# Causal attention: the four value products of a batch back to back in the next step

## The diff under test

All four value products of batch b move to the head of step b+1, behind the turn of the maxima, one right behind the other. They wait once, for all four exps of their batch and for the copy of the batch before, instead of each for its own exp. The work itself, the operands and the other engines' programs stay as they are.

```diff
             def attend_a(b, r, g):
 
-                pe.wait_ge(a_exp, G * b + g + 1)
-                if g == 0 and there(b - 1):
-                    pe.wait_ge(a_copied, b)
+                if g == 0:
+                    pe.wait_ge(a_exp, G * b + G)
+                    if there(b - 1):
+                        pe.wait_ge(a_copied, b)
                 pe.matmul(ps[32 * g:32 * g + 32, PV, :], v_a[:, r % RING_A, g, :], probs_a[:, g, :],
                           start=True, stop=True).then_inc(a_pv, 1)
 
...
                 if there(b + 1):
                     turn_max_a(b + 1, r + 1)
                 if there(b - 1):
-                    attend_a(b - 1, r - 1, G - 1)
+                    for g in range(G):
+                        attend_a(b - 1, r - 1, g)
                 if there(b + 2):
                     pe.wait_ge(a_op_in[(r + 2) % RING_A], 7 * 16 * (lap_a(b + 2, r + 2) + 1))
                 for g in range(G):
...
                         score_a(b + 2, r + 2, g)
                     if there(b):
                         keyed_a(b, r, g)
-                        if g >= 1:
-                            attend_a(b, r, g - 1)
                     if there(b - 1) and g == 2:
                         turn_y_a(b - 1)
 
             causal_steps(pe, step)
-            attend_a(B - 1, B - 1, G - 1)
+            for g in range(G):
+                attend_a(B - 1, B - 1, g)
             turn_y_a(B - 1)
```

## The program it belongs to

```python
# 16 heads of 16 columns, 4 groups of keys and values, s = 128
q = jnp.einsum('bse,hed->bhsd', x, Wq) + bq[None, :, None, :]
kg = jnp.einsum('bse,ged->bgsd', x, Wk) + bk[None, :, None, :]
vg = jnp.einsum('bse,ged->bgsd', x, Wv) + bv[None, :, None, :]
k = jnp.repeat(kg, per, axis=1)
v = jnp.repeat(vg, per, axis=1)
scores = jnp.einsum('bhqd,bhkd->bhqk', q, k) * (1.0 / np.sqrt(d))
scores = jnp.where(causal[None, None, :, :], -jnp.inf, scores)
attn = jax.nn.softmax(scores, axis=-1)
out = jnp.einsum('bhqk,bhkd->bhqd', attn, v)
```

## Baseline

| | |
|---|---|
| median of 3 runs | 1365.72 us (1364.92 to 1370.22) |
| span of the profiled execution (its own time isn't listed beside it) | 1358.7 us, mean granted clock 0.814 |
| busy in that span | PE 845.5, PEld 534.5, DVE 706.7, ACT 466.7, POOL 389.4 us |
| value products of the causal stage (L866) | 128 instructions, the first starts at 476.6, the last at 605.8 us |
| in the stretch 500 to 550 us | PE busy 49.45, DVE 21.52, ACT 20.60, POOL 6.84 us; granted clock 1.00; DMA share 0.72, 157 GB/s |

### Profiler output for the unedited kernel

The page is one execution under the profiler, slowest core; times in us unless marked ns, Lnnn a source line. Parts: engine busy times, 40 slices in busy tenths (PEclk is TensorE's granted clock), DMA queues, the critical chain, the costliest instruction groups (busy, mean ns, idle before and its releaser), DMA issues.

```text
span 1358.7 us, 20839 instructions
## 1 busy us (share of the span) xinstructions
PE 845.5 (62%) x5172; PEld 534.5 (39%) x5188; DVE 706.7 (52%) x1636; ACT 466.7 (34%) x1004; POOL 389.4 (29%) x394
## 2 busy tenths in 40 slices
PE   2448888887872299985777773213877878870000
PEld 1124555444531133322655562112666767750000
DVE  5366666665624244424566545798443444436343
ACT  2315666565631034432242320000555555540000
POOL 7500000000034111110111110001655555537775
PEclk7759999999996699995999987555888998885555
DMA  3655544445245747741221210000555555673443
GB/s 107 198 69 58 59 53 51 50 49 55 30 145 200 174 110 157 163 117 45 69 64 54 85 32 31 0 0 12 151 156 156 158 166 146 147 132 112 139 136 112
DMA packets 150597, 134.06 MB, mean 99 GB/s; under 512 B 58016, under 2 KB 136384, under 8 KB 150048
## 3 DMA queue, kind: packets, MB, share of 16 engines
q1 hardware_dynamic: 136784, 99.97, 32.4%
q0 software_dynamic: 12240, 33.44, 10.8%
q10 hardware_dynamic: 1536, 0.20, 0.1%
HBM read 92.95 MB, written 40.00 MB: 98 GB/s over the span
## 4 chain that ended last, share of the span: by engine, by line
PE 35%; issue 29%; DVE 13%; DMA 9%; POOL 6%; SPq 4%; ACT 2%; DVEq 1%; POOLq 0%; ACTq 0%
PE ps L1091 6%; PE ps L1103 5%; PE ps L866 4%; DMA step_region<-y_rows,step_region 3%; PE ps L1097 3%; DMA weights_region<-in_x 3%; DVE step_region L1672 3%; PE ps L996 2%; POOL step_region L1840 1%; DVE step_region L1631 1%; DVE step_region L1630 1%; PE ps L835 1%; PE ps L857 1%; PE ps L837 1%; SPq L475 1%
## 5 line engine op out<-in xcount | busy, mean ns | idle before, releaser
L1819 POOL DMA_INDIRECT step_region<-x_d,step_region x159 | 151.4, 952 | 235.0 <-DVE step_region L1642 180.6
L1347 DVE TENSOR_REDUCE weights_region<-ps 128x2 f32<-128x512 f32 x256 | 162.9, 683 | 57.6 <-PE ps L700 57.1
L1652 DVE COPY step_region<-ps 128x256 f32<-128x256 f32 x159 | 67.5, 425 | 156.4 <-PE ps L1097 153.6
L1091 PE MATMUL ps<-step_region 128*128 128x128 f32 x636 | 114.3, 308 | 52.7 <-issue 49.5
L1150 ACT ACTIVATE weights_region<-ps 128x1024 f32<-128x1024 f32 x128 | 129.0, 1023 | 38.0 <-PE ps L740 36.7
L1091 PEld LDWEIGHTS ps<-step_region 128*128 128x128 f32 x636 | 102.7, 216 | 81.8 <-issue 64.9
L700 PE MATMUL ps<-weights_region 96*128 96x256 bf16 x512 | 93.3, 293 | 63.8 <-DMA weights_region<-in_x 48.9
L1103 PE MATMUL ps<-weights_region,step_region 128*128 x318 | 109.7, 430 | 0.2 <-DVE step_region L1659 0.2
L1840 POOL DMA_INDIRECT step_region<-y_rows,step_region x96 | 96.5, 1005 | 41.7 <-issue 25.3
L1292 ACT ACTIVATE step_region<-weights_region 128x256 f32 x159 | 65.2, 410 | 122.0 <-DVE step_region L1624 74.9
L1747 POOL TENSOR_TENSOR weights_region<-weights_region 8x256 bf16<-8x256 f32 x32 | 20.0, 626 | 286.2 <-ACT weights_region L1136 286.2
(11 more groups left out here) (215 smaller groups left out, 1512.3 us busy)
## 6 DMA issues: line engine op xcount, KB each, us to landing
y_rows<-step_region SPq DMA_DIRECT2D x159, 128.0 KB
weights_region<-in_w SPq DMA_DIRECT2D x4, 2048.0 KB, 8.1
weights_region<-in_w SPq DMA_DIRECT2D x16, 512.0 KB, 4.0
step_region<-x_d SPq DMA_DIRECT2D x16, 256.0 KB, 3.5
step_region<-in_cond SPq DMA_DIRECT2D x16, 256.0 KB, 4.1
q_parts<-weights_region SPq DMA_DIRECT2D x24, 128.0 KB, 2.5
k_parts<-weights_region SPq DMA_DIRECT2D x24, 128.0 KB, 2.3
weights_region<-q_parts SPq DMA_DIRECT2D x16, 192.0 KB
```

The costliest lines, as they stand in the source:

```text
L1091: mm = pe.matmul(ps[:, HIDDEN + r % 2, 0:128], w1_now[:, r % 2, c * 128:(c + 1) * 128], x_turned[:, r % 2, c, :], start=c == 0, stop=c == ...
L1347: dve.tensor_reduce(neg_max[:, r % RING, :, h], ps[:, h % 2, :].rearrange("p (c t) -> p c t", c=KC), AX.X, ALU.max, negate=True).then_inc( ...
L1819: pool.indirect_dma_start(x_rows[:, r % AHEAD, :], None, x2_d, bass.IndirectOffsetOnAxis(ap=tile_token[:, r % AHEAD:r % AHEAD + 1], axis=0 ...
```

## A guess before measuring

TensorE bounds the causal stage before; afterwards waits for exps and loads hold the step at 7.0 us instead of 8.2. That saves 1.2 us over about 16 steps, 19 us: 1347 us, between 1333 and 1360 us.

## Measured

Change in run time: -1.6%.

| | before | after |
|---|---|---|
| median | 1367.97 us (4 runs, 1364.92 to 1373.99) | 1342.43 us (4 runs, 1338.89 to 1348.71) |
| ratio | 1 | 0.9841, 95% interval 0.9806 to 0.9876 |
| profiled execution | span 1358.7 us | 1342.68 us, span 1340.5 us, granted clock 0.805 |

The kernel is 1.6% faster. The forecast was 1347 us, 19 us less than before.

What follows compares the result with a forecast made beforehand.

Steps and rivals of the forecast that it cites:

- The overlap of the four products: Causal stage: four value products issued back to back overlap in column groups; TensorE's work per batch falls by about 3.1 us.
- TensorE as the limit before: Causal stage before the change: TensorE is busy 49.45 of 50 us at full clock; a batch takes about 8.2 us.
- The wait for the fourth exp: Causal stage: products need all four exps, the fourth behind three ScalarE DMA issues (1.94 us); TensorE stands about 1.5 us.
- The loads as the bound of the step: Causal stage: issues (4.1 us), landing (2.6 us), rest of a step: two steps at least about 14 us, 7.0 each.
- the remark that landings may lengthen: Causal stage: the DMA engines' share rises from 0.72 to near 0.85, so loads may land later; no time given.
- The sum: Causal stage: the step falls by 8.2 - 7.0 = 1.2 us, over about 16 steps 19 us.
- The way to the other side: Causal stage: exp and load waits in sequence, lower clock: step 8.7 us, kernel about 1374 us; within 0.5% 0.11, slower 0.04.

## Afterwards

### Why the prediction was right, and which of its steps was off

**The overlap of the four products: right, and it is the main cause.** The prediction took from the first attention that value products of four column groups, issued back to back, run side by side, so that four cost about as much as one: 4.2 us down to 1.1 us. They took 1.06 us, eight instructions, where one product of two instructions had taken 1.04 us. With one tiny full-width matmul between each two products, and all else as in the changed kernel, the four took 4.2 us again and the kernel 1388.21 us, 1.65% slower than before the change instead of 1.6% faster; with the same tiny matmuls ahead of the products it kept its gain (ratio 0.9869, interval 0.9821 to 0.9917). So the gain is not in the later place or in the one wait. The three tiny matmuls cost 39 us more between the products than ahead of them. The Trainium skill, page TensorEngine Tiling (Array Packing), section Key Properties, says that tiles work independently and that a change of the tiling mode drains TensorE. The trace is in line with both: side by side 1.06 us, and 4.2 us with a full-width matmul between. That tiny matmul was also bf16 between f32, so the runs show that it ends the overlap, and not whether its width alone does.

**TensorE as the limit before: right.** It was busy 94.23 of 95 us in the middle of the stage, at a granted clock of 1.00 (2.4 GHz). After the change it was busy 73.62 us there. The prediction put its work per step at 5.1 us. The products of the second to the fourteenth batch, in that stretch, lie 7.34 us apart ((575.65 - 487.62) / 12), and 73.62 / 95 x 7.34 is 5.7 us, at a granted clock of 0.96; an estimated 0.3 us of it is the lower clock (below). With the exp and load waits all but gone and the experts' weights moved out of the stage the products lay 5.91 us apart, and the work was 5.0 us at 1.00 (75.70 / 90 x 5.91).

**The wait for the fourth exp: right in kind, half in size.** Three DMA issues of ScalarE, 1.79 us, keep the fourth exp from starting, and the products now need it. The prediction gave this wait 1.5 us per step. In the step shown TensorE's gap is about that long, 1.43 us from the end of the last scores (545.32) to the products (546.75). But over 15 steps it waited 10.3 us for the exps, 0.7 us each, because 0.5 us of the same gap goes to a wait that the prediction left out: the turn of the row maxima needs VectorE's last reduction, which used to run while a value product did (7.4 us in 13 steps). Nor did taking the wait away help by itself: with the three issues spread over the step, the exp wait fell to 0.7 us in the whole stage, but the load wait rose from 5.5 to 12.5 us, the mean step fell only from 7.02 to 6.99 us, and the kernel was not faster (1347.51 against 1342.43 us).

**The loads as the bound of the step: right in kind; that the mean came to 7.0 us is partly luck.** The prediction added SyncE's issues, 4.1 us, a landing of 2.6 us and the rest of a step to 14 us for two steps, 7.0 us each, for all 16 batches. The trace has this chain: ScalarE's copy ends at 541.60, SyncE issues the loads from 541.82 to 546.17, the scores that wait for them start at 548.14, and the copy behind these ends at 555.51, 13.9 us for two steps. But the twelve steps in which operands are loaded took 7.35 us each on the mean, not 7.0: the landing was 3.1 us instead of 2.6, for which the prediction had only the remark that landings may lengthen, and the granted clock fell twice (an estimated 0.3 us per step, below). The last three steps load no operands any more, which the prediction did not tell apart, and there the time fell by 5.5 us, 1.8 us each. Only both together give the mean of 7.02 us.

**What held back the rest of the gain** is above all the transfer time of the loads while the experts' weights, 512 KB per step, share the DMA engines with them. The landing of the same 32 KB follows the DMA share: 2.4 us at 0.57 (with the full-width matmuls between, steps of 10 us), 2.6 at 0.71 (before the change), 3.1 at 0.83 (after it), 3.7 at 0.86 (485 to 580 us, with the exp wait taken away and the loads released earlier). Releasing the loads earlier won 0.17 us of the mean step; with the exp wait gone as well 0.37 us; and with the weights out of the stage on top of both the step fell to 5.85 us, the landing to 2.4 us at a share of 0.56, and the kernel to 1325.86 us. SyncE's chain has a part in this last step: the loads start 0.55 us sooner behind the store of the residual sum, as one issue is gone, against 1.3 us from the landing. Whether the weights' bytes or their place right ahead of the loads lengthened the landing stays open.

**The sum: right, from terms that were off both ways.** Forecast were 1.2 us per step over 16 steps, 19 us. Measured were 8.24 - 7.02 = 1.22 us over 15 steps, 18.3 us, of which 12.9 us lie in the twelve steps with loads (1.1 us each) and 5.5 us in the last three; the next stage starts 19.5 us earlier, of which 1.3 us is given back behind it. Of the 3.1 us that TensorE gave up per step, some 1.9 us were lost again: the waits for exps, maxima and loads make 1.5 us of it ((10.3 + 7.4 + 5.5) / 15), the lower clock an estimated 0.2 us.

**The way to the other side: small.** The granted clock fell in the stage, as the prediction feared, but only from 1.00 to 0.96 in the stretch from 485 to 580 us: twice, from 511.28 us, behind a wait for loads of 1.65 us, and from 555.6 us, behind one of 0.63 us, TensorE ran at 1.2 GHz for some 3.4 us. The matmuls of the scores then started every 0.43 us instead of every 0.22 us. By these rows both falls together cost an estimated 3.3 us.

### What to carry to other kernels

Matmuls that write 32 output partitions are worth issuing as a group of four different column groups with nothing between them; here a full-width matmul of 8 columns between each two took the whole overlap away. Before counting the gain, ask what comes next: here the mean step fell only from 8.2 to 7.0 us, with the DMA engines at a share of 0.83. Taking single waits away, the exps' or the loads' or both, gave no gain that the kernel's time shows (1347.51, 1341.71 and 1340.04 us against 1342.43). Moving a load that the stage doesn't need, the experts' weights, to a stage where the DMA engines are idle gave 14 us on top of these; alone it was not tried.

### What the runs showed of the hardware

- A bf16 matmul of 8 columns between two column-group matmuls of f32 takes 0.11 us of TensorE's time between them (536.34 to 536.45), but undoes an overlap worth about 1 us: the next product starts 1.08 us behind the one before it (536.45 behind 535.37), where eight instructions of four products took 1.06 us together.
- A ScalarE function behind DMA issues in program order waits for them: the fourth exp started at 546.10, though the matmul of its scores ended at 545.32 and the three issues ran from 544.14 to 545.93. The exp ahead of them ran on meanwhile (544.12, 0.60 us). Spread over the step the same three issues left TensorE an exp wait of 0.7 us in the whole stage instead of 10.3 us. The Trainium skill, page DMA: Bandwidth & Descriptors, section Issuing engines are not separate DMA queues, says that DMAs started by different engines run on the same 16 DMA engines, and that starting them from several engines saves only the time it takes to initiate them. Here that time is 1.79 us of ScalarE for three issues of 4 KB; no run moved them to another engine.
- The landing of the same 32 KB load followed the share of the DMA engines: 2.4 us at 0.56 and at 0.57 (with steps of 5.85 and of 9.97 us), 2.6 at 0.71, 3.1 at 0.83, 3.7 at 0.86.
- A wait of TensorE can stand in for another: when the exp wait fell by 9.6 us over the stage, the load wait grew by 7.0 us.
